# The three adjacency hops of a graph network, regrouped by Strassen's identity into seven half-size block products

## The chip, the cores and the metric

The kernel runs on one core of one Trainium2 chip. The metric is the device time of the whole program in microseconds (us), the slowest core's; here there is one. Lower is better.

## The reference, cut to what matters

The program is a graph autoencoder layer with two attention applications, a layernorm, and then a multi-hop graph layer. Only the last part and its preparation are touched by the change. There, `adj` is a symmetric 4096 x 4096 matrix of zeros and ones, and `x` has 4096 rows of 256 features:

```python
def _L1_gnn_ref(x, adj_norm, weight):
    out = x @ weight[0]
    p = x
    for idx in range(1, N_NEI):          # N_NEI = 4: three hops
        p = adj_norm @ p
        out = out + p @ weight[idx]
    return out
x = _layernorm(x + _L0_gnn_ref(x, adj, adj, ...), axis=-1)
x = _layernorm(x + _L1_gnn_ref(x, adj, L1_gnn_weight), axis=-1)
```

The kernel evaluates it from the inside out: z = x W3, then three times z = adj z + x W(k), with k = 2, 1, 0. So each hop is one product of the 4096 x 4096 adjacency with a 4096 x 256 matrix, plus an addend that was computed before.

## The kernel before

The program is written in raw instruction streams, one per engine, tied by semaphores. SBUF regions are laid over each other by hand (`placer`), since each stage reuses the room of the one before. The stages are, in order: attention application 1 (`application(0)`), the encoder's perceptron, attention application 2, the decoder's perceptron, then the two stages that matter here.

**The preparation** works through eight chunks (`CHUNKS`) of 512 rows. Per chunk ScalarE normalises the columns (`bn_apply`, L888), VectorE adds x (`add_x`, L1282), TensorE turns the chunk (`turn`, L649: eight 128 x 128 transposes) and multiplies it with the four hop weights (`row_products`, L659), VectorE takes the row variance (`row_variance`, L1289 to L1298), GpSimd raises it to the power -1/2 (L1437), ScalarE scales and copies the products out of PSUM (`keep_products`, L900 and L901), and GpSimd's queue stores three of the four products to the DRAM scratch `xw_scratch` (L1442, 1.5 MB a chunk). The fourth is z. It is kept as two fp32r parts, a rounded one (L901) and what the rounding left (VectorE's `split`, L1305), interleaved in `q0`.

**The hops** (`hop_block`, `contract`, L683). TensorE's weights are 128 x 128 tiles of the adjacency, the moving side is one 128-row tile of z with both parts side by side, 512 columns. One block gives 512 output rows: 32 tiles of the sum index, times 4 tiles of output rows, so 128 matmuls into the four banks of `psA` or `psB`. A hop has 8 such blocks, and there are three hops: 24 blocks, 3072 matmuls. The adjacency was stored as bytes during the attention (`adj8_scratch`). SP loads a tile group of 128 x 2048 bytes (256 KB, L436), ScalarE alone turns it into fp32r (`cast`, L907), and 16 matmuls use it. After each block VectorE adds the two halves and the addend `xw` (L1333, L1335) and splits the result again (L1339, L1341); in the last hop it runs the layernorm instead (L1260 to L1274), and GpSimd's queue stores the rows. SP loads the addend for a block (L445, 512 KB) when the block before has been read out. The last block is finished in two pairs of row tiles (`contract_by_pairs`, L696; `ending`, L1355 to L1377), so that its end overlaps.

What sets the order is each engine's own stream: a wait blocks everything behind it on that engine, and on SP's queue too.

## Time and profile before

| what | value |
|---|---|
| time, median of 3 runs (lowest, highest) | 2397.4 us (2395.62, 2397.42) |
| the profiled execution's own time | 2397.01 us |
| its span, first to last instruction | 2395.4 us |
| TensorE matmul busy | 2125.2 us, 89% |
| ScalarE busy | 1896.2 us, 79% |
| VectorE busy | 1311.7 us, 55% |
| TensorE's mean granted clock | 0.983 of full speed |
| moved by DMA | 500.50 MB, mean 209 GB/s |
| preparation (window 1575 to 1690 us) | 115 us |
| hops (1690.7 to 2387.0 us) | 696.3 us |

The span is the profiled execution's; the 1.6 us between it and that run's own time lie outside the first and last instruction. Busy shares are averages over stages with different limits, so each stage is read by itself. A matmul's mean duration contains its pipeline latency; what a stage pays for one is the stage's length divided by their number. Names such as `q`, `adj` or `mask` stand for tiles without their buffer numbers (`adj<-adj_scratch` is the load of byte tiles, `q` is `q0` or `q1`).

### The profile page before, as it was taken

Reading aid. Unit: us, or ns where it says so; the run is one execution under the profiler, and the core shown is the slowest. Engines: PE = TensorE matmul, PEld = TensorE weight load, DVE = VectorE, ACT = ScalarE, POOL = GpSimd, SP = SyncE. Lnnn points to the kernel's source line nnn. Section 1 sums busy time; section 2 is a strip of 40 time slices with the busy share of each in tenths; the row PEclk is TensorE's granted clock in tenths of the full one; section 3 lists DMA queues with packets and bytes.
Section 4 is the critical chain, followed back from the end, with each engine's and each line's share of the span. In section 5 each row is a group of like instructions: output and inputs, shape, how many; then the busy total and the mean of one; then the engine's idle time right before and its main releaser. Section 6 shows DMA issues by size and latency. Waiting matters only on the chain.

```text
span 2395.4 us, 27962 instructions
## 1 busy us (share of the span) xinstructions
PE 2125.2 (89%) x10020; PEld 1079.1 (45%) x10020; DVE 1311.7 (55%) x1263; ACT 1896.2 (79%) x1010; POOL 80.4 (3%) x105
## 2 busy tenths in 40 slices
PE   6998777777778777789999999979999999999998
PEld 2333222222222222343333333334788888888887
DVE  6887876688788766776767676643111111112222
ACT  7999999999999999869999999634555555555554
POOL 0000000000000000001010101011000000000000
PEclk8999999999999999999999999989999999999999
DMA  7999644489985445268998989323333323333333
GB/s 268 356 342 341 262 175 175 193 292 334 326 327 211 176 183 204 100 232 333 348 335 347 337 307 337 132 88 132 119 92 94 94 88 92 88 92 97 109 105 97
DMA packets 155334, 500.50 MB, mean 209 GB/s; under 512 B 11120, under 2 KB 89840, under 8 KB 128272
## 3 DMA queue, kind: packets, MB, share of 16 engines
q1 hardware_dynamic: 144960, 452.05, 52.5%
q0 software_dynamic: 8304, 33.04, 3.9%
q10 hardware_dynamic: 2016, 14.68, 1.7%
q8 instruction: 36, 0.59, 0.1%
q14 instruction: 18, 0.15, 0.0%
HBM read 327.69 MB, written 172.03 MB: 209 GB/s over the span
## 4 chain that ended last, share of the span: by engine, by line
PE 44%; ACT 27%; issue 15%; DVE 9%; DMA 3%; ACTq 0%; DVEq 0%; SPq 0%; POOL 0%; POOLq 0%
PE psA L683 15%; PE psB L683 14%; ACT ring L777 12%; ACT ring L754 9%; DVE ring L1003 6%; PE psA L539 6%; ACT ring L786 5%; PE psB L659 5%; PE psB L545 3%; DMA adj_scratch<-mask 1%; DMA scores_scratch<-ring 1%; PE psB L539 1%; PE psA L464 1%; DMA mask<-adj_scratch 0%; DVE hT L1047 0%
## 5 line engine op out<-in xcount | busy, mean ns | idle before, releaser
L1003 DVE TENSOR_TENSOR ring<-ring,mask 128x2048 f32<-128x2048 f32 x384 | 862.6, 2288 | 348.4 <-ACT ring L754 193.7
L539 PE MATMUL psA<-ring,lhs 128*64 128x512 f32 x3072 | 707.6, 606 | 209.0 <-DVE ring L1003 190.4
L777 ACT ACTIVATE ring<-f_rows,f_half 128x2048 f32<-128x2048 f32 x382 | 742.2, 1988 | 18.9 <-issue 6.2
L907 ACT ACTIVATE adjr<-adj 128x2048 fp32r<-128x2048 uint8 x192 | 368.1, 1918 | 325.4 <-PE psA L683 164.8
L539 PEld LDWEIGHTS psA<-ring,lhs 128*64 128x64 f32 x3072 | 235.9, 139 | 661.4 <-issue 587.4
L754 ACT ACTIVATE ring<-ring 128x4096 f32<-128x4096 f32 x128 | 461.0, 3601 | 0.0
L683 PE MATMUL psA<-q,adjr 128*128 128x512 f32 (+1 forms) x1536 | 350.5, 389 | 0.0
L683 PE MATMUL psB<-q,adjr 128*128 128x512 f32 (+1 forms) x1520 | 346.5, 389 | 0.0
L683 PEld LDWEIGHTS psA<-q,adjr 128*128 128x128 f32 x1536 | 288.3, 188 | 60.3 <-issue 0.5
L683 PEld LDWEIGHTS psB<-q,adjr 128*128 128x128 f32 x1520 | 285.3, 188 | 59.2
L545 PE MATMUL psB<-ring,ones 128*32 128x512 f32 x2048 | 246.2, 598 | 0.0
L539 PE MATMUL psB<-ring,lhs 128*64 128x512 f32 x1024 | 228.3, 598 | 12.8 <-DVE ring L1003 11.4
L786 ACT ACTIVATE ring<-ring 128x2048 f32<-128x2048 f32 x128 | 236.5, 1894 | 0.0
L1333 DVE TENSOR_TENSOR xw<-psA,xw 128x1024 f32<-128x1024 f32 x12 | 14.7, 1225 | 286.9 <-PE psA L683 286.9
L1333 DVE TENSOR_TENSOR xw<-psB,xw 128x1024 f32<-128x1024 f32 x11 | 13.5, 1225 | 259.5 <-PE psB L683 259.5
L539 PEld LDWEIGHTS psB<-ring,lhs 128*64 128x64 f32 x1024 | 79.0, 137 | 162.1 <-issue 144.0
L545 PEld LDWEIGHTS psB<-ring,ones 128*32 128x32 f32 x2048 | 53.4, 109 | 180.6 <-issue 180.6
L659 PE MATMUL psB<-hopw,yT 128*128 128x512 f32 x256 | 113.2, 601 | 0.0
L1415 POOL DMA_DIRECT2D mask<-adj_scratch x64 | 48.9, 764 | 1393.8 <-DVE ring L1003 1371.9
L900 ACT ACTIVATE products<-psB,row_rstd 128x768 f32<-128x768 f32 x32 | 28.8, 901 | 68.8 <-PE psB L659 68.8
L1118 DVE CAST mask<-mask 128x2048 uint8<-128x2048 f32 x64 | 78.1, 1221 | 7.5 <-DMA adj_scratch<-mask 6.6
L659 PEld LDWEIGHTS psB<-hopw,yT 128*128 128x128 f32 x256 | 48.8, 193 | 58.7 <-issue 58.1
(117 smaller groups left out, 756.4 us busy)
## 6 DMA issues: line engine op xcount, KB each, us to landing
scores_scratch<-ring SPq DMA_DIRECT2D x64, 2048.0 KB, 7.5
ring<-scores_scratch SPq DMA_DIRECT2D x64, 2048.0 KB, 9.1
mask<-in_adjT SPq DMA_DIRECT2D x64, 1024.0 KB, 8.5
adj<-adj_scratch SPq DMA_DIRECT2D x192, 256.0 KB, 2.6
adj_scratch<-mask SPq DMA_DIRECT2D x64, 256.0 KB, 8.7
mask<-adj_scratch SPq DMA_DIRECT2D x64, 256.0 KB, 3.1
mask<-adj_scratch POOLq DMA_DIRECT2D x64, 256.0 KB, 8.5
f_rows<-f_scratch ACTq DMA_DIRECT2D x14, 1024.0 KB, 8.5
```

Source lines behind the costliest of these rows:

```text
L539: mm = pe.matmul(acc[D * hh:D * hh + D, at], lhs[:, t, hh * D:(hh + 1) * D], ring[:, t, hh, at], start=first, stop=last, tile_position=(0, ...
L545: mm = pe.matmul(den[g:g + 32, k // 2 * BANK:(k // 2 + 1) * BANK], ones[:, 0:32], ring[:, t, hh, k * BANK:(k + 1) * BANK], start=first, st ...
L659: mm = pe.matmul(psB[:, at:at + BANK], yT[:, c, q, t * P:(t + 1) * P], hopw[:, q, half * BANK:(half + 1) * BANK], start=q == 0, stop=q == ...
L683: mm = pe.matmul(acc[:, m * BANK:(m + 1) * BANK], adjr[:, s, t, m * P:(m + 1) * P], src[:, ds(j, 1)].rearrange("p a k f -> p (a k f)"), st ...
L754: act.activation(both, both, ACT.Exp, scale=0.5).then_inc(exp_done[t], 1)
L777: act.activation(ring[:, t, hh], f1, ACT.Tanh, bias=f2_half[:, ds(j * STEPS + t, 1), 2 * q + hh], scale=0.5).then_inc(tanh_done[t], 1)
L786: act.activation(ring[:, t, hh], ring[:, t, hh], ACT.Exp, scale=0.5).then_inc(exp_done[t], 1)
L900: act.activation(products[c][:, t], src[:, 0:HOPS * F], ACT.Copy, scale=row_rstd[:, c, t:t + 1])
L907: act.activation(adjr[:, s].rearrange("p t x -> p (t x)"), adj8[:, s], ACT.Copy).then_inc(cast_done[s], 1)
L1003: dve.tensor_tensor(ring[:, t, hh], ring[:, t, hh], m, ALU.mult).then_inc(masked[t], 1)
L1118: dve.tensor_copy(mask8[:, t % 2], mask[:, t % 2]).then_inc(adj8_ready[t], 1)
L1415: pool.dma_start(mask8[:, t // 2].rearrange("p (h x) -> p h x", h=QUARTERS), at).then_inc(mask2_in[t // 2], 16)
```

## The change

The adjacency is seen as four blocks of 2048 x 2048 and z as four quadrants of 2048 x 128. A hop is then seven products (`PRODUCTS`) of a block, or of a sum or difference of two blocks, with a quadrant, or a sum or difference of two quadrants. Their results are added and subtracted into four result quadrants.

- The right side (2048 x 128, in a rounded part and a rest) is now TensorE's weights, and the adjacency is the moving side, 512 columns. A **unit** is one product for one quarter of 512 output rows: 16 tiles of the sum index times two parts, 32 matmuls into one PSUM bank. There are 7 x 4 = 28 units a hop and 84 in all, 2688 matmuls.
- A unit uses four groups of 128 x 2048 bytes. ScalarE casts groups 0, 1 and 2, VectorE casts group 3. Eight matmuls now use one cast and one 256 KB load.
- VectorE adds each unit's bank into `quads` (one or two instructions on 512 columns), prepares the next product's right side (`mix_right`, `round_right`, `rest_right`, one a unit), and the results, which come out turned, are turned back by TensorE: 16 turns a hop (`TURNS`), of four 128 x 128 transposes each. VectorE adds the addend to each (`write_row_tiles`, 512 columns) and writes z.
- The five sums of blocks (`SUMS`) are made once, during the preparation, on packed 32-bit words: for each of 16 quarters SP loads four byte tiles, VectorE runs two `xor` and five adds, SP stores five tiles to `sums_scratch`. The five output tiles have one buffer each, so a quarter waits for the stores of the one before. `split` is gone from the preparation.
- SP's loads of addends (`load_xw`) stand behind the byte loads of the last eight units of a hop, with a wait on `z_written`.
- In the last hop the layernorm is cut in two (`row_moments`, `row_norm`) and set between the units.

The core of the diff:

```diff
+PRODUCTS = 7
+UNITS = PRODUCTS * QUARTERS
+HALF_T = NT // HALVES
+GROUPS = HALF_T // STEPS
+SUMS = 5
...
+LEFT = [0, (1, 1), 1, (0, 0), 2, 3, 4]
+RIGHT = [((0, 0),), ((1, 0), "subtract", (0, 0)), ((1, 1),), ((0, 1), "subtract", (1, 1)),
+         ((0, 0), "add", (1, 1)), ((1, 0), "add", (1, 1)), ((0, 0), "add", (0, 1))]
+SHIFTED = (5, 6)
+LAST_ADDED = ((5, 3), (1, 6))
+TURNS = [((5, 1, 3), (0, 0, 0)), ((5, 1, 3), (0, 1, 0)), ((5, 2, 3), (0, 0, 1)), ((5, 2, 3), (0, 1, 1)),
+         ((5, 3, 3), (0, 0, 2)), ((5, 3, 3), (0, 1, 2)), ((6, 0, 3), (0, 0, 3)), ((6, 0, 3), (0, 1, 3)),
+         ((6, 1, 3), (1, 0, 0)), ((6, 1, 3), (1, 1, 0)), ((6, 2, 3), (1, 0, 1)), ((6, 2, 3), (1, 1, 1)),
+         ((6, 3, 2), (1, 0, 2)), ((6, 3, 2), (1, 1, 2)), ((6, 3, 2), (1, 0, 3)), ((7, 0, 2), (1, 1, 3))]
...
+            def load_quarters(q):
+                if q >= 2:
+                    sp.wait_ge(quarters_summed, SUMS * (q - 1))
+                for k in range(4):
+                    sp.dma_start(quarter_in[:, q % 2, k], bytes_of(k // 2, k % 2, q // GROUPS, q % GROUPS)
+                                 ).then_inc(quarter_read[q % 2], 16)
+            def store_sums(q):
+                for k, o in enumerate((0, 2, 1, 3, 4)):
+                    sp.wait_ge(quarters_summed, SUMS * q + k + 1)
+                    sp.dma_start(sums_dram[o, q], sums8[o][:]).then_inc(sums_stored[o], 16)
...
+            def load_left(n, p, c):
+                u = unit(n, p, c)
+                for g in range(GROUPS):
+                    if u:
+                        sp.wait_ge(cast_done[g], u + START)
+                    if isinstance(LEFT[p], int):
+                        if n == 0:
+                            sp.wait_ge(sums_stored[LEFT[p]], 16 * (c * GROUPS + g + 1))
+                        at = sums_dram[LEFT[p], c * GROUPS + g]
+                    else:
+                        at = bytes_of(*LEFT[p], c, g)
+                    sp.dma_start(adj8[g][:], at).then_inc(mask_in[g], 16)
...
+            def load_xw(n, pair):
+                r = n * CHUNKS + pair
+                if r >= 2:
+                    sp.wait_ge(z_written, 2 * (r - 1))
+                sp.dma_start(xw[:, r % 2], xw_dram[ds(pair * CT, CT), :, HOPS - 1 - n].rearrange("t p f -> p t f")
+                             ).then_inc(xw_in[r % 2], 16)
...
+            load_quarters(0)
+            load_quarters(1)
+            for q in range(QUARTERS * GROUPS):
+                store_sums(q)
+                if q + 2 < QUARTERS * GROUPS:
+                    load_quarters(q + 2)
+                if q % 2 and q // 2 + 2 < CHUNKS:
+                    load_xT(q // 2 + 2)
+                if q == QUARTERS * GROUPS - 3:
+                    load_left(0, 0, 0)
+            for k in range(2):
+                sp.wait_ge(prod_stored[k], 16 * CHUNKS // 2)
+            for o in range(SUMS):
+                sp.wait_ge(sums_stored[o], 16 * QUARTERS * GROUPS)
...
-                with sp.Fori(0, BLOCKS) as ib:
-                    for c in range(2):
-                        with sp.Fori(0, ITERS // 2) as jp:
-                            for s in range(2):
-                                sp.wait_ge(cast_done[s], n * APP + ib * ITERS + c * (ITERS // 2) + jp + START)
-                                sp.dma_start(adj8[:, s], adj8_dram[
-                                    ds(((2 * ib + c) * ITERS + 2 * jp + s) * (P * STEPS) + 1, P * STEPS)].rearrange(
-                                        "(p t) x -> p (t x)", p=P)).then_inc(hop_adj_in[s], 16)
-                        if n == 0:
-                            for k in range(2):
-                                sp.wait_ge(prod_stored[k], 16 * CHUNKS // 2)
-                        sp.wait_ge(hop_evac[c], n * BLOCKS + ib + START)
-                        sp.dma_start(xw[:, c], xw_dram[ds((2 * ib + c) * CT, CT), :, HOPS - 1 - n].rearrange(
-                            "t p f -> p t f")).then_inc(xw_in[c], 16)
+                for p in range(PRODUCTS):
+                    for c in range(QUARTERS):
+                        if n or p or c:
+                            load_left(n, p, c)
+                        if p >= PRODUCTS - 2:
+                            load_xw(n, (p - PRODUCTS + 2) * QUARTERS + c)
...
-                for t in range(STEPS):
-                    j = (2 * jp + s) * STEPS + t
-                    for m in range(CT):
-                        mm = pe.matmul(acc[:, m * BANK:(m + 1) * BANK], adjr[:, s, t, m * P:(m + 1) * P],
-                                       src[:, ds(j, 1)].rearrange("p a k f -> p (a k f)"),
-                                       start=first and t == 0, stop=last and t == STEPS - 1)
-                mm.then_inc(hop_contracted[s], 1)
...
+            def turn_quads(n, after):
+                for i, (place, (rows, half, c)) in enumerate(TURNS):
+                    if place != after:
+                        continue
+                    r = n * len(TURNS) + i
+                    pe.wait_ge(unit_added, unit(n, LAST_ADDED[rows][half], c) + 1)
+                    if r >= 4:
+                        pe.wait_ge(z_written, r - 3)
+                    for t in range(CT):
+                        here = slice(c * BANK + t * P, c * BANK + (t + 1) * P)
+                        mm = pe.transpose(psB[:, (r % 4) * BANK + t * P:(r % 4) * BANK + (t + 1) * P],
+                                          quads[:, rows, half, here], ident[:])
+                    mm.then_inc(quads_turned, 1)
...
+                for g in range(GROUPS):
+                    pe.wait_ge(cast_done[g], u + 1 + START)
+                    for t in range(STEPS):
+                        for k in range(2):
+                            mm = pe.matmul(acc, w[:, g * STEPS + t, k], adjr[:, g, t], start=g + t + k == 0,
+                                           stop=g == GROUPS - 1 and t == STEPS - 1 and k == 1)
+                    mm.then_inc(hop_contracted[g], 1)
+                    if n and p == 0:
+                        turn_quads(n - 1, (PRODUCTS, c, g))
+                    turn_quads(n, (p, c, g))
...
+            def cast(n, p, c, g):
+                u = unit(n, p, c)
+                act.wait_ge(mask_in[g], masks_read + 16 * (u + 1))
+                act.wait_ge(hop_contracted[g], u + START)
+                act.activation(adjr[:, g].rearrange("p t x -> p (t x)"), adj8[g][:], ACT.Copy,
+                               bias=-1.0 if p in SHIFTED else 0.0).then_inc(cast_done[g], 1)
...
+            def sum_quarters(q):
+                a11, a12, a21, a22 = [quarter_in[:, q % 2, k].bitcast(I32) for k in range(4)]
+                to = [tile[:].bitcast(I32) for tile in sums8]
+                dve.wait_ge(quarter_read[q % 2], 16 * 4 * (q // 2 + 1))
+                for o in range(SUMS):
+                    dve.wait_ge(sums_stored[o], 16 * q)
+                dve.tensor_scalar(to[3], a22, ONE_OF_EACH, None, ALU.bitwise_xor)
+                dve.tensor_scalar(to[4], a11, ONE_OF_EACH, None, ALU.bitwise_xor).then_inc(flipped, 1)
+                dve.tensor_tensor(to[0], a21, a22, ALU.add).then_inc(quarters_summed, 1)
+                dve.tensor_tensor(to[2], a11, a22, ALU.add).then_inc(quarters_summed, 1)
+                dve.tensor_tensor(to[1], a11, a12, ALU.add).then_inc(quarters_summed, 1)
+                dve.wait_ge(flipped, q + 1)
+                dve.tensor_tensor(to[3], to[3], a12, ALU.add).then_inc(quarters_summed, 1)
+                dve.tensor_tensor(to[4], to[4], a21, ALU.add).then_inc(quarters_summed, 1)
...
-                split(ch, 0)
-                split(ch, 1)
...
+                sum_quarters(2 * ch)
+                if ch == CHUNKS // 2 + 1:
+                    dve.wait_ge(prod_hi, HALF_T)
+                    round_right(0)
+                    rest_right(0)
                 if ch + 1 < CHUNKS:
                     row_variance(ch + 1)
-                split(ch, 2)
-                split(ch, 3)
+                sum_quarters(2 * ch + 1)
...
+            def cast(u, p):
+                g = GROUPS - 1
+                dve.wait_ge(mask_in[g], masks_read + 16 * (u + 1))
+                dve.wait_ge(hop_contracted[g], u + START)
...
+                elif p == 4:
+                    dve.tensor_tensor(c11, c11, new, ALU.add)
+                    ins = dve.tensor_tensor(c22, c22, new, ALU.add)
+                elif p == 5:
+                    ins = dve.tensor_tensor(c11, c11, new, ALU.add)
+                else:
+                    ins = dve.tensor_tensor(c22, c22, new, ALU.add)
+                ins.then_inc(unit_added, 1)
...
+                dve.wait_ge(xw_in[pair % 2], 16 * (pair // 2 + 1))
+                dve.wait_ge(quads_turned, count or r + 1)
+                dve.tensor_tensor(z[:, first + a:first + b, f],
+                                  psB[:, bank * BANK + a * P:bank * BANK + b * P].rearrange("p (t x) -> p t x", t=b - a),
+                                  xw[:, pair % 2, a:b, f], ALU.add).then_inc(z_written, 1)
...
+                        cast(u, p)
+                        if u:
+                            add_unit(u - 1)
+                        if n == final:
+                            finish_rows()
+                        before = (p, c - 1, GROUPS - 1) if c else (p - 1, QUARTERS - 1, GROUPS - 1)
+                        write_rows(n, before)
+                        if n == final:
+                            rows_normal(before)
```

Three places of the instruction order matter. **VectorE in the preparation**, one chunk before (lines of the kernel before):

```order
L1305 SCALAR_TENSOR_TENSOR q_89<-psB,row_rstd,q_89 128x256 x2
L1289 BN_STATS ln_stats<-psA 128x6 x4
L1293 BN_AGGR ln_mom<-ln_stats 128x2 x4
L1298 TENSOR_SCALAR row_var<-ln_mom 128x4
L1305 SCALAR_TENSOR_TENSOR q_89<-psB,row_rstd,q_89 128x256 x2
L1282 TENSOR_TENSOR yT<-yT,xTc 128x1024
```

and one half chunk now (lines of the changed kernel; L1382 to L1391 are `row_variance`; the adds on words are the rows marked ISA):

```order
L1375 TENSOR_TENSOR yT<-yT,xTc 128x1024
L1400 TENSOR_SCALAR sums_3_101<-quarter_in 128x512
L1401 TENSOR_SCALAR sums_4_105<-quarter_in 128x512
L1402 ISA sums_0_98<-quarter_in 128x1024
L1403 ISA sums_2_100<-quarter_in 128x1024
L1404 ISA sums_1_99<-quarter_in 128x1024
L1406 ISA sums_3_101<-sums_3_101,quarter_in 128x1024
L1407 ISA sums_4_105<-sums_4_105,quarter_in 128x1024
L1382 BN_STATS ln_stats<-psA 128x6 x4
L1386 BN_AGGR ln_mom<-ln_stats 128x2 x4
L1391 TENSOR_SCALAR row_var<-ln_mom 128x4
```

The four small splits of a chunk went, and two blocks of seven instructions came, each ahead of something that TensorE needs: the row variance or the next chunk's addition of x.

**SP's queue in the hops**, before:

```order
L436 ISA [waits cast_done0]
L436 REGISTER_ALU
L436 DMA adj_93<-adj_scratch 128x2048
L436 ISA [waits cast_done1]
L436 DMA adj_93<-adj_scratch 128x2048
L433 REGISTER_ALU
L433 COMPARE_AND_BRANCH
L445 ISA [waits hop_evac1]
L445 DMA xw<-xw_scratch 128x4x256
```

and now, at the last units of the last hop (the same pattern stands in each hop):

```order
L508 DMA xw<-xw_scratch 128x4x256 [waits z_written]
L501 DMA adj_0_96<-sums_scratch 128x2048 [waits cast_done0]
L501 DMA adj_1_97<-sums_scratch 128x2048 [waits cast_done1]
L501 DMA adj_2_103<-sums_scratch 128x2048 [waits cast_done2]
L501 DMA adj_3_104<-sums_scratch 128x2048 [waits cast_done3]
L508 DMA xw<-xw_scratch 128x4x256 [waits z_written]
L539 DMA out_dram<-z 128x2x256 [waits out_ready] x2
```

Before, an addend stood behind the loop over eight byte loads of a block; now one stands behind every four byte loads, and the four of the next unit stand behind it.

**VectorE in the last unit of the last hop** now, from that unit's cast on:

```order
L1465 TENSOR_SCALAR adjr<-adj_3_104 128x2048
L1494 TENSOR_TENSOR quads<-quads,psA 128x512
L1363 SCALAR_TENSOR_TENSOR ln_small<-ln_mom,ln_small 128x4
L1367 TENSOR_SCALAR z<-z,ln_small 128x256 x4
L1507 TENSOR_TENSOR z<-psB,xw 128x4x128 x2
L1351 BN_STATS ln_stats<-z 128x6 x4
L1355 BN_AGGR ln_mom<-ln_stats 128x2 x4
L1358 TENSOR_SCALAR ln_small<-ln_mom 128x4
L1507 TENSOR_TENSOR z<-psB,xw 128x4x128 x3
L1363 SCALAR_TENSOR_TENSOR ln_small<-ln_mom,ln_small 128x4
L1367 TENSOR_SCALAR z<-z,ln_small 128x256 x4
```

Behind them come the moments and the normalisation of one more block of rows, the same instructions again, and only then the sums of the last unit's bank (L1494, two halves of 256 columns). Before, the block ahead of the last was normalised while TensorE worked on the last one.

## Rows read from the trace of the kernel before

**Rows 1.** Windows: busy us of each engine in three stretches, clock, DMA share, GB/s
```profile
core 0: us, PE busy (x) PEld busy (x) DVE busy (x) ACT busy (x) POOL busy (x), PEclk, DMA share, GB/s
1560.00:1575.00 15.00, 4.21 (x11) 2.78 (x12) 10.90 (x24) 2.93 (x4) 0.82 (x2) 0.50 0.19 57
...
1575.00:1690.00 115.00, 115.00 (x309) 53.88 (x308) 35.52 (x100) 51.14 (x76) 13.62 (x15) 0.99 0.35 125
1690.70:2387.00 696.30, 696.30 (x3072) 576.21 (x3071) 113.23 (x186) 365.65 (x192) 13.47 (x15) 1.00 0.32 97
```
**Rows 2.** Chain that ended last, its first and last hop blocks (start, length)
```profile
1690.68 29.05 PE psA L683 x128
1719.73 29.01 PE psB L683 x128
...
2358.02 25.39 PE psB L683 x112
```
**Rows 3.** Timeline of the preparation: start us, us, engine, line
```profile
1567.62 0.16 DVE L1024 TENSOR_TENSOR norm<-par,norm 128x2 f32<-128x2 f32 x1
...
1570.79 1.94 PE L649 MATMUL psA<-ident,yT 128*128 128x128 f32 x8 [15.82 <-DVE yT L1282]
...
1574.64 0.17 DVE L1298 TENSOR_SCALAR row_var<-ln_mom 128x4 f32<-128x4 f32 x1
...
1654.40 1.04 PE L649 MATMUL psA<-ident,yT 128*128 128x128 f32 x8
...
1655.27 13.90 PE L659 MATMUL psB<-hopw,yT 128*128 128x512 f32 x32
```
**Rows 4.** DMA issues of the page: KB each, median us from issue to landing
```profile
adj<-adj_scratch SPq DMA_DIRECT2D x192, 256.0 KB, 2.6
xw_scratch<-products POOLq DMA_DIRECT2D x8, 1536.0 KB, 6.7
xw<-xw_scratch SPq DMA_DIRECT2D x24, 512.0 KB, 4.3
xTc<-in_xT SPq DMA_DIRECT2D x8, 512.0 KB, 5.1
```
**Rows 5.** Windows, columns as above: two of the hops, one of attention application 2
```profile
1744.00:1764.00 20.00, 20.00 (x90) 16.53 (x90) 4.37 (x4) 10.25 (x6) 0.00 (x0) 1.00 0.25 78
1750.00:2390.00 640.00, 637.03 (x2811) 527.16 (x2809) 109.99 (x189) 334.46 (x175) 13.44 (x15) 1.00 0.31 95
1100.00:1400.00 300.00, 284.61 (x1288) 99.02 (x1286) 202.24 (x166) 300.00 (x163) 30.59 (x41) 1.00 0.90 338
```
**Rows 6.** DMA queues in the window 1575 to 1690: packets, MB, share of 16 engines
```profile
q0 software_dynamic: 1904, 11.01, 27.4%
```
**Rows 7.** Groups by line: busy, mean ns of one, idle before and its releaser
```profile
L907 ACT ACTIVATE adjr<-adj 128x2048 fp32r<-128x2048 uint8 x192 | 368.1, 1918 | 325.4 <-PE psA L683 164.8 <-PE psB L683 160.6
L1118 DVE CAST mask<-mask 128x2048 uint8<-128x2048 f32 x64 | 78.1, 1221 | 7.5 <-DMA adj_scratch<-mask 6.6 <-issue 0.9
L1003 DVE TENSOR_TENSOR ring<-ring,mask 128x2048 f32<-128x2048 f32 x384 | 862.6, 2288 | 348.4 <-ACT ring L754 193.7 <-ACT ring L786 148.3 <-DMA mask<-adj_scratch 6.3
L1355 DVE TENSOR_TENSOR xw<-psB,xw 128x512 f32<-128x512 f32 x2 | 1.4, 688 | 20.3 <-PE psB L696 20.3
L1333 DVE TENSOR_TENSOR xw<-psA,xw 128x1024 f32<-128x1024 f32 x12 | 14.7, 1225 | 286.9 <-PE psA L683 286.9
L1260 DVE BATCH_NORM_STATS2 ln_stats<-total 128x6 f32<-128x256 f32 x28 | 9.8, 414 | 0.2
L1265 DVE BATCH_NORM_AGGREGATE ln_mom<-ln_stats 128x2 f32<-128x6 f32 x28 | 2.6, 156 | 0.3
L1274 DVE TENSOR_SCALAR total<-total,ln_small 128x256 f32<-128x256 f32 x28 | 9.7, 409 | 0.3
L1430 POOL TENSOR_TENSOR ln_small<-ln_small,minus_half 128x4 f32<-128x4 f32 x7 | 7.2, 1029 | 645.1 <-DVE ln_small L1268 645.1
```
**Rows 8.** Timeline of the end: last matmuls, VectorE behind them, the last store
```profile
2383.24 3.79 PE L696 MATMUL psB<-q,adjr 128*128 128x512 f32 x16
...
2388.34 0.68 DVE L1355 TENSOR_TENSOR xw<-psB,xw 128x512 f32<-128x512 f32 x1
...
2391.89 1.39 SPq L449 DMA_DIRECT2D out_dram<-total  x2
```

More of the change, by code:

```diff
@@ L23 @@
 U8 = mybir.dt.uint8
+I32 = mybir.dt.int32
 ds = bass.ds
@@ L420, in _, with load_xT @@
                 second(b, ITERS - 1)
-            sp.wait_ge(contracted[STEPS - 1], 2 * APP + START)
-            for ch in range(CHUNKS):
+            def load_xT(ch):
                 c = ch % 2
@@ new lines, in _ @@
+            for c in range(2):
+                pe.wait_ge(row_stats[c], CHUNKS // 2)
+            pe.wait_ge(prod_hi, NT)
+            for n in range(HOPS):
+                for p in range(PRODUCTS):
+                    for c in range(QUARTERS):
+                        multiply(n, p, c)
+            for k in range(2):
+                pe.wait_ge(unit_added, HOPS * UNITS + k)
+                pe.wait_ge(z_written, HOPS * len(TURNS) - 1)
+                for t in (2 * k, 2 * k + 1):
+                    here = slice((QUARTERS - 1) * BANK + t * P, (QUARTERS - 1) * BANK + (t + 1) * P)
+                    mm = pe.transpose(psB[:, (3 * k) * BANK + t * P:(3 * k) * BANK + (t + 1) * P], quads[:, 1, 1, here], ident[:])
+                mm.then_inc(quads_turned, 1)
@@ L913, in _ @@
                 if ch == CHUNKS - 1:
-                    for s in range(2):
-                        cast(0, s)
+                    cast(0, 0, 0, 0)
                 keep_products(ch)
@@ new lines, in _, with write_rows @@
+            rows_of = [z[:, b * CT:(b + 1) * CT] for b in range(CHUNKS)]
+            final = HOPS - 1
+            gate = [0]
+            def write_rows(n, after):
+                done = False
+                for i, (place, (rows, half, c)) in enumerate(TURNS):
+                    if place == after:
+                        write_row_tiles(n * len(TURNS) + i)
+                        done = True
+                if done:
+                    dve.wait_ge(z_written, n * len(TURNS) + sum(place <= after for place, _ in TURNS))
@@ new lines, in rows_normal, with finish_rows @@
+            def rows_normal(place):
+                for b in range(CHUNKS - 1):
+                    rows, c = b // QUARTERS, b % QUARTERS
+                    whole = max(at for at, (r, _, k) in TURNS if (r, k) == (rows, c))
+                    if whole == place:
+                        row_moments(b, rows_of[b])
+                        gate[0] = b + 1
+            def finish_rows():
+                if gate[0]:
+                    row_norm(gate[0] - 1, rows_of[gate[0] - 1])
+                    gate[0] = 0
```

322 lines of the change are left out of this document (170 added, 152 removed).

## The prediction

> **What bounds the kernel now.** I read the windows by stage first, since a change to two stages must be read in those stages. In the hops TensorE is busy for all of 696.30 us, with 3072 matmuls, at full clock [rows 1]. That is 696.3 / 3072 = 0.2267 us a matmul. The chain of waits confirms it: 23 blocks of 128 matmuls follow each other at 29.01 us with nothing between them, and the last 112 and 16 end it [rows 2]. ScalarE's cast takes 1.918 us [rows 7] for 16 matmuls of 3.63 us, so it is covered. In the preparation TensorE is busy 115 of 115 us too, VectorE 35.5, and the DMA engines carry 0.35 of what they could [rows 1]. So both stages are TensorE's, and fewer matmuls shorten the second one, as long as VectorE and the transfers, which get most of the new work, stay below TensorE. The rest of the prediction asks where they do not.
>
> **Matmuls.** 84 units of 32 are 2688, that is 384 fewer of the same shape: 384 x 0.2267 = **-87.0 us**. Moving and weight side trade places but both stay 128 x 128 against 512 columns of fp32r.
>
> **Turning back.** In the preparation eight transposes fill the time from 1654.40 to the next product at 1655.27 [rows 3], 0.109 us each, 0.44 for a turn of four. 47 of the 48 turns lie ahead of the last matmul, on TensorE: **+20.7 us**. The Trainium skill says otherwise ("TensorE: Matmul & The Clock Gate", Part 4: PE-mode transpose): some 275 ns for a 128 x 128 transpose inside a kernel. By that, as an estimate, the term would be 47 x 4 x 0.275 = 51.7 us; the trace does not agree, 0.109 us a transpose with the page's case in a stream of work.
>
> **A unit in the steady state** has 32 x 0.2267 = 7.25 us. ScalarE needs 3 x 1.918 = 5.75. VectorE has one cast, up to two sums on 512 columns (0.69 each) and one step on 2048 columns for the next right side (2.29 at most) [rows 7]. The byte-to-fp32r cast is not in the trace on VectorE. Below it could be 1.22 (the cast of 2048 elements the other way), above 2.29 (the two-source instruction on 2048) [rows 7]. I take 1.22, since it is the same kind of instruction on the same bytes. Then VectorE has 4.9 of 7.25 us, and even with 2.29 it fits. Nothing is paid here.
>
> **The preparation.** Here the transfers are what I expect to end last. New traffic: 16 quarters x 9 tiles x 0.262 MB = 37.7 MB. Old: 8 x 1.57 = 12.6 MB of products, six more pieces of x with 3.1 MB [rows 4], and the first unit's bytes, 1.05 MB. What do the engines give? With only byte tiles and addends on them they moved 78 GB/s at a share of 0.25, and 95 at 0.31 [rows 5]: 312 and 306 GB/s when busy. The products went at 11.01 MB in 27.4% of 115 us, 349 GB/s [rows 6]. So (37.7 + 3.1 + 1.05) / 0.312 = 134 us, plus 12.6 / 0.349 = 36: 170 us against the 115 that TensorE needs. The chain within a quarter cannot hide it: a quarter waits for the stores of the one before (single buffers), and row variance and addition of x stand behind a quarter on VectorE, so TensorE goes at the same pace. The loads start when the coefficients are there, 1567.8 [rows 3]. 170 us later is 1738; a 256 KB load lands in 2.6 us [rows 4], of which 0.84 is moving, so add 1.8: 1740. The second unit's loads wait for that: 2.6, three ScalarE casts 5.8, two groups of matmuls 3.6, its end at 1752.0. Less two units at full pace (14.5), the hops start in effect at 1737.5 instead of 1690.7 [rows 2]: **+46.8 us**. The lower end: all 54.5 MB at 376 GB/s, the 338 at a share of 0.90 of application 2 [rows 5], gives 145 us and +22. The upper end: the adds on words are issued on 1024 halfwords; I price them at 0.69 (two sources of 2 KB), they could cost 1.225 like 1024 elements [rows 7]. Then a quarter's five adds and two xors take about 7.3, the landing 2.6, and half of a chunk's variance and addition 1.7, 11.6 us; 16 of them from 1574.8 [rows 3] end 21 us later: +67.
>
> The Trainium skill gives about 358 GB/s as the limit of HBM for a core ("DMA: Bandwidth & Descriptors", Specifications). By that, as an estimate, 54.5 MB take 152 us, and the term would be some +29; the 349 of the products agrees, the 312 of the small loads does not.
>
> **The new round trip at the end of each hop.** The addend of a row block may only be loaded when the one two before has been used (`z_written`). That load stands on SP's queue ahead of the next unit's four byte loads. The fourth of these is cast by VectorE, ahead of the very write that releases the next addend. So there is a loop: write, addend (0.524 MB) and four tiles (1.05 MB), cast, bank sum, two writes. The transfer leg is 1.57 MB / 0.312 = 5.0 plus 1.8 = 6.8 us. VectorE's leg is 1.22 + 0.69 + 2 x 0.69 + 0.3 for gaps = 3.6. Together 10.4 us, where TensorE needs 7.25 + 2 x 0.44 = 8.13. Counted from the end of the matmuls of the sixth product's second unit: the releases come at 3.6, 14.0, ... the sixth at 55.6. Then the next hop's first unit gets its first tile 4.3 us later (0.79 MB / 0.312 + 1.8), three casts 5.9, two groups and a turn 4.0: it ends at 69.8. Unhindered it would end at 0.88 + 5 x 8.13 + 8.57 + 7.69 = 57.8. So 12.0 us are lost at each of two hop boundaries: **+24.0 us**. The first two trips are still hidden by the lead that ScalarE's and VectorE's casts have on TensorE; the later ones are not.
>
> **The last hop.** Each of VectorE's legs also has a normalisation of a row block ahead of the writes (4 x 0.409 and a small one, 1.9 us) [rows 7]. The loop is 12.3 us. The last unit's cast starts at 10.4 + 4 x 12.3 = 59.6. VectorE then has cast 1.22, sum 0.69, normalisation 1.9, two writes 1.38, moments 2.45 (4 x 0.414, 4 x 0.156, a small one), three writes 2.07, normalisation 1.9, moments 2.45, GpSimd's power 1.03 with nothing beside it, normalisation 1.9, and some 0.9 of gaps: 17.9 us before it touches the last bank. 77.5, against the unhindered end of the matmuls at 0.88 + 40.65 + 8.57 = 50.1: **+27.4 us**. Before, the end ran from about 2387.0 to 2395.4, 8.4 us [rows 8]; now both halves of the bank, a turn and a write come first, some 9.2 in all: **+0.8**.
>
> **Sum**: -87.0 + 20.7 + 46.8 + 24.0 + 27.4 + 0.8 = +32.7. The profiled execution took 2397.0 us, 0.4 below the median of 2397.4, so the forecast is 2397.0 + 32.7 = **2430 us**.
>
> **Rivals.**
> 1. *The saving comes through* (faster). Place: SP's loop. If the trip of addend and four tiles takes under 4.5 us, no unit is stretched, and of the last hop only VectorE's backlog of 17.9 - 8.6 = 9.3 stays. With the preparation at +22: -87.0 + 20.7 + 22 + 9.3 + 0.8 = -34, **2363 us**. For it: an addend alone lands in 4.3 us and a tile in 2.6 [rows 4], so perhaps they overlap more than I add. Against it: 1.57 MB in 4.5 us would be 349 GB/s with no fixed part at all. With the preparation at +22 the whole turns faster once the trip is under 6.3. Chance 0.15.
> 2. *Engines at 376 GB/s throughout.* Preparation +22, trip 6.0, boundaries 7.6 each, last hop 23.0: -5, **2392 us**. Chance 0.15.
> 3. *VectorE at one element a cycle* in the byte cast and the adds on words: preparation +67 (20 more), and each of VectorE's legs 1.07 longer (six more at each boundary and in the last hop, 18). Both together give 2468; the adds alone 2450; between them **2459 us**. Chance 0.15.
> 4. *Turns at the rate of the first eight transposes*, 1.94 us for eight [rows 3], 0.24 each: 47 x 4 x 0.24 = 45.6, 25 more, **2455 us**. Those eight came after an idle TensorE, the later ones in a stream speak against it. Chance 0.03. The Trainium skill's figure above would put the turns there too.
>
> TensorE's clock is not priced: it was 0.50 in the 15 us in which TensorE worked only 4.2 [rows 1]. In the longer preparation there is slack for it; at a boundary, where TensorE idles about 5 us, it could cost one or two.
>
> **How the numbers follow.** My own case has 0.52. The range 2384 to 2458 takes in rival 2, and most of rival 3; what is left out is rival 1 and the far ends. About 0.2% (some 5 us) is what a measurement of this kernel can tell from no change. Faster: rival 1 and over half of rival 2, 0.24. Same: 0.04. Slower: 0.72.
>
> **What the profile after would show.** Right: the first product's units begin at 1735 to 1745; DMA share over 0.8 from 1570 to 1740; VectorE's first sum of a quarter waits for the stores; TensorE has gaps of 2 to 3 us a unit in the last units of each hop, with VectorE's cast waiting for the byte load; VectorE is busy for about 18 us without a gap before its last bank sum; matmuls at 0.227 and turns at 0.44. Wrong: a preparation near 120 us, units of 8.1 us throughout, or VectorE's casts at 2.3 us.

## The result and the profile after

The changed kernel takes **2449.34 us** in the median (2447.93 to 2450.2), the kernel before 2397.41 on the same chip: ratio 1.0216 [1.0203, 1.0228], slower. The forecast was 2430, range 2384 to 2458. The profiled execution took 2447.93 us, its span is 2446.3 us against 2395.4: 50.9 more.

First the windows of the preparation, columns as in [rows 1], and then the chain that ended last, in order of time (start, length, what):

```profile
1578.00:1760.00 182.00, 133.39 (x314) 62.51 (x313) 84.83 (x184) 51.77 (x78) 15.13 (x16) 0.86 0.78 280
1600.00:1700.00 100.00, 70.71 (x171) 34.33 (x172) 47.03 (x104) 26.20 (x41) 7.93 (x8) 0.86 0.80 290
```
```profile
1575.63 8.80 PE psB L749 x16
1593.73 7.21 DMA xTc<-in_xT
1616.68 7.90 DMA xTc<-in_xT
1639.01 8.83 DMA xTc<-in_xT
...
1747.38 10.16 PE psB L749 x16
1759.13 6.83 DMA xw_scratch<-products
1770.61 154.16 PE psA L793 x672
1929.89 4.75 DMA adj<-sums_scratch
1939.67 4.77 DMA adj<-sums_scratch
1949.53 4.67 DMA adj<-sums_scratch
...
1983.31 5.76 PE psA L793 x24
1989.52 154.17 PE psA L793 x680
...
2367.94 4.85 DMA adj<-sums_scratch
2379.73 5.12 DMA adj<-sums_scratch
2391.78 5.08 DMA adj<-sums_scratch
2403.82 5.08 DMA adj<-sums_scratch
2415.80 5.38 DMA adj<-sums_scratch
```

Before, this chain was TensorE alone from 1690.68 on [rows 2]. Now three things stand in it. In the preparation it is the load of x's next piece, every 22 to 26 us, while the DMA engines have a share of 0.78. After the preparation it is the store of the last products (6.83 us). Between the steady parts (680 matmuls in 154.17 us, 0.2267 each as before) it is the loads of byte tiles, every 9.8 us at a hop boundary and every 12.0 in the last hop.

The waits from 1575 to 1763 (engine, line, releaser: total, times, longest) name who pays for the first:

```profile
DVE yT L1375 <- DMA xTc<-in_xT: 70.1, 6, 12.6
...
DVE sums L1400 <- DMA sums_scratch<-sums: 17.1, 7, 9.3
ACT adjr L994 <- DMA adj<-sums_scratch: 10.5, 1, 10.5
...
PE psB L749 <- ACT z L987: 8.0, 1, 8.0
```

Where the wait for x comes from is in the timeline of SyncE's queue and of VectorE:

```profile
1653.23 2.02 SPq L480 DMA_DIRECT2D quarter_in<-adj_scratch  x4
1657.04 2.72 SPq L487 DMA_DIRECT2D sums_scratch<-sums  x5
1659.80 2.35 SPq L480 DMA_DIRECT2D quarter_in<-adj_scratch  x4
1662.20 0.45 SPq L473 DMA_DIRECT2D xTc<-in_xT  x1
```
```profile
1670.95 1.23 DVE L1375 TENSOR_TENSOR yT<-yT,xTc 128x1024 f32<-128x1024 f32 x1 [11.54 <-DMA xTc<-in_xT]
1672.09 0.42 DVE L1400 TENSOR_SCALAR sums<-quarter_in 128x512 int32<-128x512 int32 x1
```

x's piece is issued behind the odd quarter's five stores and four loads, and lands 8.7 us later. VectorE's next instruction is the addition of that piece, and the next quarter's sums, whose bytes are long there, stand behind it. So the two quarters of a chunk, the piece's trip and the addition run one after the other: a loop over SyncE, a DMA and VectorE that keeps none of them busy.

The last two waits belong together, near the end of the preparation. ScalarE's stream has the cast of the hops' first tile group ahead of the last chunk's copies out of PSUM:

```python
                if ch == CHUNKS - 1:
                    cast(0, 0, 0, 0)
                keep_products(ch)
```

The cast waits 10.5 us for its byte tile, whose load SyncE issued at 1736.03, behind the stores of the fourteenth quarter and the loads of the sixteenth. The copies wait behind the cast, and TensorE, which needs their PSUM room, stands for 8.0 us before its last sixteen products. This wait is in every kernel below that makes the sums.

The accounts, against the times of before: matmuls -87.0, turns +20.7, the hops' effective start +72.7 (first unit's start reckoned back from the chain, 1770.61 - 7.25 = 1763.4, less 1690.7; 2.9 of it is a later start of the whole stretch, outside the change), boundaries +17.7, last hop and end +24.9. That is +49.0 of the 50.9. The other 1.9 is in the first hop's 672 matmuls, 154.16 us instead of 152.3: from 1770.6 to 1775.0, after TensorE had waited 4.0 us, the granted clock was 0.62 of full speed, between its two levels (1.2 and 2.4 GHz), and 12 matmuls took 4.39 us instead of 2.72.

### The profile page after: what moved, and what is told of

Same layout as the page of the kernel before. It is cut to its first block, busy times and chain, and to the rows that moved or that the text cites. A ratio compares the mean times of both kernels' runs of the same rounds, so it can differ in the third digit from the quotient of the medians.

```text
span 2446.3 us, 26775 instructions
## 1 busy us (share of the span) xinstructions
PE 2091.4 (85%) x9828; PEld 1042.6 (43%) x9828; DVE 1588.2 (65%) x1589; ACT 1992.9 (81%) x1070; POOL 83.3 (3%) x105
## 4 chain that ended last, share of the span: by engine, by line
PE 33%; ACT 24%; issue 15%; DVE 14%; DMA 11%; SPq 2%; ACTq 0%; DVEq 0%; POOL 0%; POOLq 0%
PE psA L793 19%; ACT ring L863 10%; ACT ring L840 8%; DVE ring L1094 7%; PE psA L629 7%; ACT ring L872 5%; DMA adj<-sums_scratch 4%; PE psB L635 3%; DMA xTc<-in_xT 2%; DMA adj_scratch<-mask 2%; PE psB L629 1%; DVE z L1507 1%; SPq L501 1%; PE psB L749 1%; SPq L480 1%
## 5 line engine op out<-in xcount | busy, mean ns | idle before, releaser
L793 PE MATMUL psA<-adjr,right 128*128 128x512 f32 x2688 | 623.6, 393 | 32.1 <-ACT adjr L994 30.6
L994 ACT ACTIVATE adjr<-adj 128x2048 fp32r<-128x2048 uint8 x252 | 465.1, 1910 | 213.3 <-DMA adj<-sums_scratch 108.4
L793 PEld LDWEIGHTS psA<-adjr,right 128*128 128x128 f32 x2688 | 507.0, 189 | 143.0 <-issue 32.8
L1467 DVE CAST adjr<-adj 128x2048 fp32r<-128x2048 uint8 x60 | 73.6, 1227 | 205.1 <-PE psA L793 198.9
L749 PE MATMUL psB<-hopw,yT 128*128 128x512 f32 x256 | 124.6, 648 | 8.0 <-ACT z L987 8.0
L1465 DVE TENSOR_SCALAR adjr<-adj 128x2048 fp32r<-128x2048 uint8 x24 | 29.4, 1227 | 115.6 <-DMA adj<-sums_scratch 80.2
L739 PE MATMUL psA<-ident,yT 128*128 128x128 f32 x64 | 13.9, 389 | 54.9 <-DVE yT L1375 54.9
L1375 DVE TENSOR_TENSOR yT<-yT,xTc 128x1024 f32<-128x1024 f32 x8 | 9.8, 1225 | 71.8 <-DMA xTc<-in_xT 70.1
```

The costliest lines, as they stand in the source:

```text
L749: mm = pe.matmul(psB[:, at:at + BANK], yT[:, c, q, t * P:(t + 1) * P], hopw[:, q, half * BANK:(half + 1) * BANK], start=q == 0, stop=q == ...
L793: mm = pe.matmul(acc, w[:, g * STEPS + t, k], adjr[:, g, t], start=g + t + k == 0, stop=g == GROUPS - 1 and t == STEPS - 1 and k == 1)
L994: act.activation(adjr[:, g].rearrange("p t x -> p (t x)"), adj8[g][:], ACT.Copy, bias=-1.0 if p in SHIFTED else 0.0).then_inc(cast_done[g], 1)
L1467: dve.tensor_copy(to, adj8[g][:]).then_inc(cast_done[g], 1)
```

## The experiments

Each kernel was timed with the kernel before on the same chip: 2397.01 us for the first four, 2399.21 for the next four, 2397.02 for the last three.

**e1_x_early.** x's piece ahead of the even quarter's stores.
```diff
             for q in range(QUARTERS * GROUPS):
+                if q % 2 == 0 and q // 2 + 2 < CHUNKS:
+                    load_xT(q // 2 + 2)
                 store_sums(q)
...
-                if q % 2 and q // 2 + 2 < CHUNKS:
-                    load_xT(q // 2 + 2)
```


> The only edit: in the preparation each piece of x is loaded ahead of the stores and loads of the even quarter before it, instead of behind them. Theory A (a serial trip through SP's queue: sum, store, byte loads, x, addition of x, next sum) says that VectorE's 70 us of waiting for x go and the stage is then set by its bytes, 51 MB at the 359 GB/s that the engines gave when busy, some 145 to 152 us instead of 182: 2449 - 30 = about 2419 us. Theory B (the DMA engines are saturated, the wait for x is only where it shows) says less than 8 us gained, 2441 or more, with the waits moved to the stores of the sums.

Measured: 2418.43 us, 1.0087 [1.0070, 1.0104]. Same transfers, same instructions, one issue moved: 31 us. In the traces the stretch from the first transposes to the hops' effective start went from 189.7 to 163.0 us, 27 less; most of the other 4 is that this execution came to the stretch 3.8 us earlier. The wait for x is gone from the profile, and VectorE waits for the stores of the sums instead:

```profile
DVE sums L1400 <- DMA sums_scratch<-sums: 55.7, 12, 6.8
```

**e2_xw_pool.** The addends on GpSimd's queue, so that SyncE's byte loads don't stand behind their release.
```diff
-                        if p >= PRODUCTS - 2:
-                            load_xw(n, (p - PRODUCTS + 2) * QUARTERS + c)
...
+            for n in range(HOPS - 1):
+                for pair in range(CHUNKS):
+                    load_xw(n, pair)
```


> The only edit: the addends of the hops are loaded by GpSimd's queue, so that SP's byte loads no longer stand behind a wait on the written rows. Theory A (the round trip write, addend, tiles, cast stretches the last units of each hop) says that the units there fall to 8.1 us, the two boundaries gain some 9 us each, and in the last hop the stretched units (12 us) go but VectorE's backlog of some 9 us stays: about 15 gained. In all -33, 2416 us. Theory B (bandwidth or VectorE's own load sets the units of 10 to 12 us) says less than 8 us gained.

Measured: 2411.11 us, 1.0057 [1.0040, 1.0074], 38 us less than the change. I had expected 33, with some 9 us of VectorE's backlog left in the last hop. In the chain of waits the boundary's units now follow each other at 8.15 us, which is TensorE's own 7.25 + 2 x 0.44:

```profile
1921.72 7.29 PE psA L783 x32
1929.89 7.28 PE psA L783 x32
```

**e3_both.** Both edits.

> Both edits of the two runs before together. They act in different stages, so the gains should add: with theory A on both about 2449 - 63 = 2386 us, which would beat the kernel before (2397). If only one theory holds, about 2418; if neither, 2440.

Measured: 2385.29 us, 0.9942 [0.9926, 0.9959]. The two edits, an order of issues each, turn the change from 2.2% slower to 0.6% faster than before, and together they give 64 us of the 69 that they give one by one. The preparation now looks full from 1600 to 1700, but TensorE's wait for ScalarE behind it has grown to 17.4 us:

```profile
1600.00:1700.00 100.00, 90.17 (x227) 42.03 (x226) 58.07 (x130) 35.26 (x56) 8.95 (x10) 0.93 0.98 360
```
```profile
ACT adjr L984 <- DMA adj<-sums_scratch: 29.3, 4, 19.8
...
PE psB L739 <- ACT z L977: 17.4, 1, 17.4
```

**e4_no_sums.** The change without the sums: their loads, xors, adds and stores are left out, and the five products that use them take a plain block, so that its output is not the reference's.
```diff
-                sum_quarters(2 * ch)
...
-                store_sums(q)
-                if q + 2 < QUARTERS * GROUPS:
-                    load_quarters(q + 2)
```


> Left out: the block sums (their loads, xors, adds and stores); the five products that use a sum take a plain block instead, so every hop has its full work but other values. It gives the price of making the sums by itself. If the hops are what they are and the preparation falls back to the time it had before the change, 73 us go: about 2376 us. Then the hops by themselves would be some 21 us shorter than before the change, from 87 less for matmuls, 21 more for turns, 18 more at the boundaries and 25 more in the last hop. If something else than the sums had lengthened the preparation, more than 2385.

Measured: 2385.06 us, 0.9951 [0.9934, 0.9967]: 64 less than the change, not 73. The preparation is back at TensorE's pace, yet the hops start in effect at 1704.49 - 7.25 = 1697.2 and not at 1690.7:

```profile
1583.46 13.74 PE psB L738 x32
1598.07 13.74 PE psB L738 x32
...
1693.32 6.51 DMA xw_scratch<-products
1704.49 154.01 PE psA L782 x672
```

So 6.5 us of the preparation's term are not sums: 0.9 of them a later start of the stretch, the rest the handover: SyncE's next loads and VectorE's second right side wait for the last products' store. ScalarE's early cast finds its tile here without a wait, and TensorE's 8.0 us are gone with it.

**e5_half_loads.** e3_both with half of the quarters' loads; the sums are built from the two tiles that are left, so its output is not the reference's.
```diff
-                for k in range(4):
+                for k in (0, 3):
                     sp.dma_start(quarter_in[:, q % 2, k], ...
```


> The kernel of e3_both with two of the four tile loads of each quarter left out: the sums are built from the other two tiles, so that the loads are 8.4 MB fewer, while VectorE's list, the stores and their order stay. Values differ from the reference's. Theory A (with both serial trips gone the preparation is bound by the DMA engines at 360 GB/s): 8.4 MB are worth 23 us, so some 20 to 23 us less than e3_both's 2385, about 2363. Rival B (it is bound by the time from a sum's store to VectorE's next write of that tile, or by VectorE): no change, 2383 to 2386.

Measured: 2378.41 us, 0.9910 [0.9895, 0.9925]. 7 us less than e3_both's (9 when each is set against its own kernel before), not 20: **my theory that bytes at 360 GB/s bound e3_both fell**. Of the same 100 us the window shows now 0.87 of the engines at 314 GB/s, and VectorE still waits 48.0 us for stores of sums. TensorE's wait for ScalarE is 11.0 us, 6.4 less than in e3_both, so part of the gain lies there. Rival B, no change, doesn't hold either.

**e6_norm_on_act.** e3_both with three of the last hop's normalisations on ScalarE.
```diff
+            for b in range(CHUNKS // 2, CHUNKS - 1):
+                act.wait_ge(ln_small_done, CHUNKS + 3 * b + 3)
...
+                    ins = act.activation(here, here, ACT.Identity, bias=ln_small[:, 2, t:t + 1], ...
```


> The kernel of e3_both with the last hop's normalisations of the blocks 4, 5 and 6 on ScalarE, which is idle from its last cast on. Theory A (behind the last cast VectorE's list bounds the end): three times 1.3 us leave the list ahead of the last bank sum, and a wait of 1.2 us on GpSimd's power with them: 4 to 5 us less than e3_both, about 2381. Rival B (the waits of that stretch for addends and powers grow by what the list loses): within 1 us of e3_both.

Measured: 2383.92 us, 0.9940 [0.9925, 0.9955]. The difference to e3_both, 1.4 us or, set against each one's kernel before, 3.6, is within what the runs vary. The profile says why it is small: VectorE lost 4 us of work ahead of its last bank sum, and its waits grew, for TensorE's turn from 0.23 to 1.64 us, for the addend from 1.53 to 2.34, for GpSimd's power from 1.16 to 2.37. From the last unit's cast to the last bank sum it is 15.7 us instead of 16.5: that is rival B, within 1 us.

```profile
2367.49 0.69 DVE L1507 TENSOR_TENSOR z<-psB,xw 128x512 f32<-128x512 f32 x1 [2.34 <-DMA xw<-xw_scratch]
...
2372.68 0.16 DVE L1361 SCALAR_TENSOR_TENSOR ln_small<-ln_mom,ln_small 128x4 f32<-128x4 f32 x1 [2.37 <-POOL ln_small L1640]
2372.76 0.88 DVE L1494 TENSOR_TENSOR quads<-quads,psA 128x256 f32<-128x256 f32 x2
```

**e7_handover.** e3_both without SyncE's waits ahead of the hops, the second right side one unit later.
```diff
-            for k in range(2):
-                sp.wait_ge(prod_stored[k], 16 * CHUNKS // 2)
-            for o in range(SUMS):
-                sp.wait_ge(sums_stored[o], 16 * QUARTERS * GROUPS)
             for n in range(HOPS):
...
+                            step = c - (gp == 0)
+                            if 0 <= step < 3:
+                                (mix_right, round_right, rest_right)[step](gp + 1)
```


> The kernel of e3_both with the handover to the hops loosened: SyncE's loads of units 1 to 3 no longer wait for the last products' and sums' stores, and VectorE makes the second product's right side in units 1 to 3 instead of 0 to 2, so that it waits for these stores one unit later. Theory A (that wait of 11 us costs the hops' first units 6 us): about 2379. Rival B (the stores' engines are full until then, and the loads come no earlier): within 1 us of e3_both, 2385.

Measured: 2378.58 us, 0.9913 [0.9898, 0.9928]: 7 us less than e3_both (9 against each one's before), the 6 of the handover and perhaps a little more.

**e8_all.** e3_both, e6 and e7 together.

> The edits of e3_both, e6_norm_on_act and e7_handover together. If each theory A holds, the gains add: 2385 less 4.5 and 6, about 2375, 0.9% under the kernel before. If only one holds, 2379 to 2381.

Measured: 2380.8 us (2375.71 to 2381.43), 0.9920 [0.9907, 0.9934]. Not 2375; it can't be told from e7_handover alone.

**e9_two_sums.** e3_both with a second set of sum tiles, in room that the fp32r tiles don't need yet.
```diff
+    even = placer(inv_at - 8 * 1024)
+    even_sums8 = [even(f"even_sums8_{o}", [P, STEPS * BANK], U8, 1) for o in range(4)]
+    even_sums8 += [hop("even_sums8_4", [P, STEPS * BANK], U8, 1)]
+    sums8 = [even_sums8, sums8]
...
-                for o in range(SUMS):
-                    dve.wait_ge(sums_stored[o], 16 * q)
+                dve.wait_ge(sums_stored[q % 2], 16 * SUMS * (q // 2))
```


> The kernel of e3_both with a second set of the five sum tiles in SBUF, used for the even quarters, so that VectorE's write of a sum waits for the stores of two quarters before and not of one. Theory A (between 1600 and 1700 us the DMA engines are full at 360 GB/s, so that the wait for stores is their fullness seen from VectorE; only the stretch's two ends have room): 2 to 10 us less than e3_both's 2385, about 2379. Rival B (the serial trip of the single set bounds the preparation, as the half of the loads gave back only 7 us and not 20): 15 us less or more, under 2370.

Measured: 2372.92 us, 0.9903 [0.9886, 0.9919]: 12 us less than e3_both, between the two theories. The windows tell the rest:

```profile
1600.00:1700.00 100.00, 85.44 (x224) 39.13 (x222) 62.33 (x133) 34.72 (x54) 10.18 (x11) 0.96 1.03 394
```

The engines that looked full at 360 GB/s move 394. The wait for the stores has gone, and VectorE now waits for the loads of quarters (21.1 us for the even ones, 13.3 for the odd); from 1600 to 1700 the bytes do bound it, as far as waits show it. Behind that, TensorE still waits 15.6 us for ScalarE.

**e10_two_half.** e9_two_sums with half of the loads, as in e5_half_loads.

> The kernel of e9_two_sums with two of the four tile loads of each quarter left out, as in e5_half_loads; values differ from the reference's. If with the second set of tiles no serial trip is left, the 8.4 MB at 360 GB/s show in full: 20 to 23 us less than e9_two_sums, unless TensorE's own pace of the preparation (14.6 us a chunk) stops it at some 15. If a serial trip is left elsewhere, under 10 us less.

Measured: 2359.97 us, 0.9838 [0.9822, 0.9855], 13 us less than e9_two_sums. The chain of waits has TensorE alone up to 1679.7:

```profile
1599.74 13.73 PE psB L744 x32
1614.35 13.74 PE psB L744 x32
```

A chunk takes 14.6 us there, as in the kernel without the sums: TensorE's own pace. The end of the stretch is not at that pace. ScalarE's early cast waits 9.1 us for its tile, TensorE 6.6 us behind it, and the hops start in effect at 1716.63 - 7.25 = 1709.4, 134.9 us after the first transposes. In e4_no_sums that was 125.5.

**e11_best.** e9, e6 and e7 together, and the last bank sum ahead of VectorE's wait for the power.

> The edits of e9_two_sums, e6_norm_on_act and e7_handover together, with the last bank sum ahead of the wait for the last but one block's power on VectorE. e8_all without the second set gave 2380.8 in median and 2376.5 profiled; the second set is worth 2 to 10 us (A) and the order of the end 2: about 2371, between 2366 and 2377.

Measured: **2367.92 us** (2365.38 to 2369.83), 0.9878 [0.9862, 0.9895], with the reference's whole work. It beats both kernels: 1.2% under before, 81 us under the change. TensorE still waits 13.4 us for ScalarE at the end of the preparation. Its last unit on VectorE, where the bank sum no longer waits:

```profile
2352.66 0.17 DVE L1357 TENSOR_SCALAR ln_small<-ln_mom 128x4 f32<-128x4 f32 x1
2352.74 0.88 DVE L1496 TENSOR_TENSOR quads<-quads,psA 128x256 f32<-128x256 f32 x2
2355.26 0.16 DVE L1362 SCALAR_TENSOR_TENSOR ln_small<-ln_mom,ln_small 128x4 f32<-128x4 f32 x1 [1.65 <-POOL ln_small L1641]
```

## Why the prediction was right in sign and 19 us short

**Matmuls, -87.0: right.** 0.2267 us each in the steady parts of the hops; only the first hop has the 1.9 us of a lower clock. **Turns, +20.7: right.** Between hindered units the timeline shows eight transposes in 1.03 to 1.04 us, and where nothing hinders (e2_xw_pool) two turns make a unit 0.9 longer. Rival 4 falls. The 275 ns that the prediction set beside this from the Trainium skill ("TensorE: Matmul & The Clock Gate", Part 4: PE-mode transpose) are no price for a transpose in a stream. They are near the 272 ns that the profile has as the mean duration of one, which contains the pipeline's latency:

```profile
L776 PE MATMUL psB<-ident,quads 128*128 128x128 f32 x188 | 24.3, 272 | 0.0
```

**Steady units, 0: right.** VectorE's byte cast, bounded between 1.22 and 2.29, takes 1.227; the adds on words, taken at 0.69, take 0.68. Rival 3 falls. The groups of the page:

```profile
L1467 DVE CAST adjr<-adj 128x2048 fp32r<-128x2048 uint8 x60 | 73.6, 1227 | 205.1 <-PE psA L793 198.9
```

**The preparation, +46.8: the step that failed**, in four parts; it measured 72.7, or 69.8 without the later start. (a) The step said that the transfers would end last, and named the store of the sums as the one serial trip. The serial trip was another: x's piece, which the step counted as bytes (3.1 MB) and not as a place in SyncE's queue. e1_x_early shows it, 31 us for moving one issue. Of the signs in the profile that I had named, the DMA share from 1570 to 1740 was on the line, 0.80, the waits for the stores were 17.1 us against 70.1 for x, and the first product began at 1759, not 1735 to 1745. The trip that I had named is real too, but second: once x was out of the way VectorE waited 55.7 us for the stores, and a second set of tiles gave 12 (e9_two_sums). (b) The rate of 312 GB/s was too low. It was worked out from a share of 0.25 in a stretch with small loads [rows 5]. The change moves 280 at 0.78 (359 when busy), and e9_two_sums 394. (a) and (b) offset each other: too few bytes a microsecond hid a loop of waits that I had not counted. The stretch from 1578 to 1760 moved 280 GB/s x 182 us = 51.0 MB. At 394 GB/s they are 129 us, where it took 182: with the right rate and no loop the step would have come out far below what was measured. (c) The wait for the last products' store at the handover was not in the sum; e4_no_sums puts it at 6 us and e7_handover at 7 to 9. (d) Nor was ScalarE's cast ahead of the last copies: TensorE stood for 8.0 us in the change, 17.4 in e3_both, 13.4 in e11_best, and not at all without the sums. No run moves this cast, so what it is worth is not shown.

The prediction took the Trainium skill's figure of about 358 GB/s ("DMA: Bandwidth & Descriptors", Specifications) as a limit, and the 359 and 360 of the change and of e3_both looked like it. The page has it as a stack's 716 GB/s divided by two cores; here one core runs, and the 394 over 100 us of e9_two_sums show that 358 did not bind it.

**Hop boundaries, 24.0: mechanism right, size off.** Between the ends of the sixth product's second unit (1924.77, 2143.69, 2362.87) lie 218.92 and 219.18 us; 28 units and 16 turns take 210.2, so 8.7 and 9.0 are lost, 17.7 together. The loop is write, addend, byte loads, cast, write, as one trip in the timeline shows:

```profile
1947.57 0.37 SPq L508 DMA_DIRECT2D xw<-xw_scratch  x1
1948.04 1.88 SPq L501 DMA_DIRECT2D adj<-sums_scratch  x4
...
1954.29 1.23 DVE L1465 TENSOR_SCALAR adjr<-adj 128x2048 fp32r<-128x2048 uint8 x1 [6.74 <-DMA adj<-sums_scratch]
1955.43 0.68 DVE L1494 TENSOR_TENSOR quads<-quads,psA 128x512 f32<-128x512 f32 x1
1956.03 1.28 DVE L1507 TENSOR_TENSOR z<-psB,xw 128x512 f32<-128x512 f32 x2
1957.34 0.37 SPq L508 DMA_DIRECT2D xw<-xw_scratch  x1
```

It turns in 9.8 us, where the sum had 10.4. The mis-sized term is VectorE's leg, not the transfers: from the addend's issue to the cast it is 1954.29 - 1947.57 = 6.7 us, as in the sum (6.8), so the 312 GB/s and the 1.8 did no harm here. From the cast to the next issue it is 3.05 where the sum had 3.6, as instructions that follow each other overlap and the 0.3 for gaps was not needed. Over the first leg and five trips that is 3 us a boundary.

**Last hop and end, 28.2: mechanism right, 3 too much.** From 2362.87 to the span's end at 2446.3 are 83.4 us, 24.9 over the unhindered 58.5. The loop is 12.0 us (12.3 in the sum), by two errors that nearly cancel:

```profile
2401.43 0.37 SPq L508 DMA_DIRECT2D xw<-xw_scratch  x1
...
2408.92 1.23 DVE L1465 TENSOR_SCALAR adjr<-adj 128x2048 fp32r<-128x2048 uint8 x1 [5.46 <-DMA adj<-sums_scratch]
...
2413.45 0.37 SPq L508 DMA_DIRECT2D xw<-xw_scratch  x1
```

The transfer leg is 7.5 us (6.8 in the sum), VectorE's leg 4.5 (5.5). VectorE's list ahead of the last bank is 16.0 us (17.9 in the sum), and not without a gap: 1.38 of it is a wait for a turn and 1.16 one for GpSimd's power. It is shorter as instructions of a kind that follow each other overlap: four normalisations take 1.38 us where I had 4 x 0.409. In e2_xw_pool loop and boundaries go together, and of their 42.6 us 38 come back.

**The rivals.** Rival 1's mechanism, a faster turn of the loop, did not happen by itself. Its place was right all the same: what it needed, SyncE's loads free of the addends, is e2_xw_pool's edit. Rival 2's engine rate of 376 was nearer than my 312, but without an effect while the loop of x set the pace. Rival 3's number for the adds alone, 2450, is the measured one by chance, as the adds did not cost what it supposed. The range, said to take in most of rival 3, ended at 2458, below that rival's own 2459.

The sum of the errors: preparation +25.9 (2.9 of it the later start), boundaries -6.3, last hop -3.3, and 1.9 in the first hop, nearly all of it the lower clock at its start, 18.2 of the 18.2 us between a span difference of 50.9 and the forecast's 32.7. That the time came to lie inside the range owes something to luck: within the preparation the low rate hid part of the missing loop, and the boundaries and the last hop were put 9.6 us too high.

## What to carry to other kernels

When a change puts new work on a queue and on an in-order engine, walk each loop that crosses both (issue, landing, the consumer, what the consumer's next instruction releases) and price it beside the sum of bytes: here two places in a queue were worth 64 us, three quarters of what the saved matmuls gave, and no byte or instruction had to go. A DMA share near 1 is not yet a bound: halve the bytes and see, or loosen the buffers, which raised the rate from 360 to 394 GB/s. And a stretch has several bounds close together: after each one removed (x's trip, single sum tiles, bytes) the next gave only what lay between the two. Look at the stretch's end by itself too: a window over its middle did not show that one cast, placed early on ScalarE, held TensorE for 13.4 us even in the best kernel.

## What was not expected of the hardware

A DMA share of 0.98 with 360 GB/s and one of 1.03 with 394 came from the same tiles in the same sizes; the edit between the two only lets a quarter's sums be written while the stores of the one before are under way. The rate from a lightly used stretch, GB/s over share, gave 306 to 312, and so underestimates what the engines move by a fifth.

An integer add on 512 packed 32-bit words a partition is issued as a custom instruction on 1024 halfwords and takes 0.68 us, what a float add with 512 elements takes. So four bytes are summed at the price of one float.

After the gaps TensorE's granted clock is lower: 0.86 in the preparation of the change, 0.93 in e3_both's, 0.96 in e9_two_sums', against 1.00 before (all from 1600 to 1700). The chain that ended last holds little of it: its last sixteen products took 10.16 us, where sixteen at full clock take 6.88 (e10_two_half), 3.3 more, and its first sixteen 8.80, as before the change (8.78). What the lower clock costs off that chain, no run here separates.
